# Cross and window attention for four batches: an input load moved up, the rotary tables moved, the window mask in quarters, a limit left out, the last residual split, and a new order of units

## The diff under test

- `load_x(1)` is issued after the loads for the output of the first cross attention and ahead of `wd_loads`; batches 2 and 3 keep their place.
- `rotary_tables()` becomes a unit of its own on VectorE, the sixth of stream Z's first item, and the first P unit no longer calls it. In VectorE's new order it stands behind batch 1's normalised input (unit A1.norm) and ahead of batch 0's third and fourth value tile.
- The mask is written by four 64x64 matmuls of 512 columns for each tile, one for each window half and head half; the table's first entry now masks the earlier window for all rows.
- The limit at -128 and 127 is left out.
- In layer 1 GpSimd adds y (with its bias) to x ahead of time, and VectorE adds the matmul's result straight to x.
- The order strings of all five engines are written anew.

```diff
 "sync":
-        "Z4 U26 Z1 U6 Z2 W1 Z1",
+        "Z4 U32 Z3 W1 Z1",
 "gpsimd":
-        "X3 Z1 X2 P1 X1 P2 Z1 P2 U1 P1 U1 P1 U1 X1 P1 U1 F1 Z1 U1 F1 P1 U1 X1 U1 P1 F1 P1 U1 P1 U1 F2 Z1 F1 U2 P2 U1 "
+        "X4 Z1 X2 P3 Z1 P1 U1 P1 U1 P2 X1 U1 P1 U1 F1 Z1 U1 F1 U1 P1 U1 P2 F1 P1 U1 X1 F1 U1 F1 U1 P1 U2 P1 F1 Z1 P2 "
...
 "tensor":
-        "X3 Z1 X1 V1 X2 V1 X2 V2 X1 Z1 V2 X1 V1 Z1 V2 X1 V2 X1 K3 X1 K19 V1 K2 V1 X1 K1 V1 K1 V2 X1 V1 K1 X1 V2 K1 X1 "
+        "X3 Z1 X1 V1 X2 V1 X1 V1 X1 V1 X1 V1 Z1 V1 X1 V2 Z1 V2 K14 X1 K5 X1 K1 V3 K1 X1 K4 V1 X1 V4 X2 K1 V1 X2 V3 K6 "
...
 "vector":
-        "X5 V2 Z1 X2 Z1 V1 Z2 X2 V1 Z1 X2 V1 X3 V2 X1 V1 X1 V1 Z1 V2 X2 Z1 V1 X2 P1 X3 V1 P1 X2 P3 V1 P2 V1 P1 V1 X1 "
+        "X3 Z1 V1 X2 V1 X2 V1 Z3 X1 Z1 V1 X3 V1 X3 Z1 V2 X1 V1 X1 V2 Z1 V1 X2 Z1 V1 X2 P1 X3 V1 P1 X2 P3 V1 P2 V1 P1 "
...
                     sp.dma_start(dst, src).then_inc(o_in, 16)
+                load_x(1)
                 for dst, src in wd_loads:
...
-                for b in batches[1:]:
+                for b in batches[2:]:
                     load_x(b)
...
                 g.tensor_tensor(yb, yb, b2_row[:, l].unsqueeze(1).to_broadcast([P, TILES, D]), ALU.add).then_inc(plus_ready_l.sem, 1)
+                if l:
+                    xb = x[:, it.batch]
+                    pool.wait_ge(*plus_ready_l(it))
+                    g.tensor_tensor(xb, xb, yb, ALU.add).then_inc(x_plus_ready.sem, 1)
...
-                    masked = mask[:, min(t, 1)].unsqueeze(1).to_broadcast([P, CH, P])
-                    for half in halves:
-                        mm(to[half].rearrange("p (c k) -> p c k", c=CH), ident_b, masked, start=True, stop=False, skip_group_check=True)
+                    for j in halves:
+                        for half, heads in enumerate((lo, hi)):
+                            masked = mask[heads, min(2 * t + j, 1)].unsqueeze(1).to_broadcast([WIN, CH, P])
+                            mm(to[half][j * WIN:(j + 1) * WIN].rearrange("p (c k) -> p c k", c=CH), ident_b[heads, heads], masked,
+                               start=True, stop=False, tile_position=(WIN * half, WIN * j), skip_group_check=True)
...
                     last = v.tensor_scalar(tmp[:, t], src[:, t], r[:, t:t + 1], scale[:, t - first:t - first + 1], ALU.mult, ALU.mult)
-                step(last)
-                for t in some:
-                    last = v.tensor_scalar(tmp[:, t], tmp[:, t], 127.0, -128.0, ALU.min, ALU.max)
                 step(last)
...
                 v.tensor_copy(wt2.rearrange("p c d -> p (c d)"), turned[:, F:2 * F]).then_inc(ps.empty(it, "wturn"), 1)
                 yield
+                rotary_tables()
+                yield
...
                 if it.index == 0:
-                    rotary_tables()
                     dve.wait_ge(wint_ready, 1)
...
-                dve.wait_ge(*plus_ready_l(it))
-                v.tensor_tensor(yb, yb, four(ps.bank(it, "Z")), ALU.add).then_inc(ps.empty(it, "Z"), 1)
+                dve.wait_ge(*(x_plus_ready(it) if l else plus_ready_l(it)))
+                to = x[:, it.batch] if l else yb
+                v.tensor_tensor(to, to, four(ps.bank(it, "Z")), ALU.add).then_inc(ps.empty(it, "Z"), 1)
                 dve.wait_ge(*ps.drained(it, "Z"))
-                if l == 0:
-                    dve.sem_inc(y_ffn.sem, 1)
-                else:
-                    v.tensor_tensor(x[:, it.batch], x[:, it.batch], yb, ALU.add).then_inc(x2_ready.sem, 1)
+                dve.sem_inc((x2_ready if l else y_ffn).sem, 1)
...
-    before_first = (np.arange(P)[:, None] < WIN) & (k < WIN)
+    before_first = k < WIN
```

More of the change, by code:

```diff
@@ L484, in build @@
         plus_ready_l = counter("plus_ready_l", ffn)
+        x_plus_ready = counter("x_plus_ready", [it for it in ffn if it.layer == 1])
         y_ffn = counter("y_ffn", [it for it in ffn if it.layer == 0])
@@ L1148, in integer_step, with rotary_tables @@
                 step(v.tensor_scalar(q_step[:, which, cols], s[:, 0], w_step[:, which, 1:2], None, ALU.mult))
+            def rotary_tables():
+                dve.wait_ge(weights_in, 16 * len(loads))
+                dve.wait_ge(pads_zeroed, 3)
+                for l in layers:
+                    for k in range(2):
+                        for s in range(2):
+                            v.tensor_tensor(rot[l][:, 2 * k + s], rot_const[:, 2 * k + s],
+                                                   qk_scale[:, l, k, s].unsqueeze(1).to_broadcast([P, TILES, LD]), ALU.mult)
             def weight_units(it):
```

## What the kernel has to compute

```
x += cross_attention_0(LN(x), ctx)      # 16 heads of 8, 77 keys, with biases
x += two_layers(LN(x))                  # per layer:
        q,k,v = shift(y) @ wqkv          #   8 heads of 64
        q,k = rotary(l2norm(q)*q_scale), rotary(l2norm(k)*k_scale)
        y += window_attention(q,k,v) @ wo   # 64 queries see their own and the 64 keys before
        h  = LN(shift(y)) @ w1 + b1;  y += (a * gelu(g)) @ w2 + b2
x += cross_attention_1(LN(x), ctx, bias[16,512,77])
x += bitlinear(gelu(bitlinear(x)))      # q = clip(round(x*scale), -128, 127), scale = 127/max|x|
```

## Where the time went without the edit

| | |
|---|---|
| Median of three runs | 757.89 us (753.37 to 759.18) |
| The profiled execution | 759.17 us, span of the profile 757.4 us |
| PE busy | 620.7 us, 82% of the span |
| DVE busy | 558.1 us, 74% |
| ACT busy | 441.3 us, 58% |
| POOL busy | 238.4 us, 31% |
| mean granted clock of TensorE | 0.934 of full speed |

### Profiler output for the unedited kernel

The page is one execution under the profiler, slowest core; times in us unless marked ns, Lnnn a source line. Parts: engine busy times, 40 slices in busy tenths (PEclk is TensorE's granted clock), DMA queues, the critical chain, the costliest instruction groups (busy, mean ns, idle before and its releaser), DMA issues.

```text
span 757.4 us, 16460 instructions
## 1 busy us (share of the span) xinstructions
PE 620.7 (82%) x6368; PEld 424.3 (56%) x6368; DVE 558.1 (74%) x1344; ACT 441.3 (58%) x1083; POOL 238.4 (31%) x153
## 2 busy tenths in 40 slices
PE   5888877879899987688797899849889998899833
PEld 3565544557555763464564656626557676576621
DVE  3829877795878665855756877688787658979986
ACT  2233413674597668278567578557865963952814
POOL 2001221441224423334345135431443423503420
PEclk9899977998999999899999999959999999999975
DMA  8380001000200010020020020001102000000000
GB/s 223 102 183 1 2 0 37 13 3 2 50 1 2 21 31 1 1 49 1 2 49 1 2 48 2 2 0 29 36 2 49 2 2 1 2 1 15 2 15 14
DMA packets 27993, 19.00 MB, mean 25 GB/s; under 512 B 14894, under 2 KB 23692, under 8 KB 27916
## 3 DMA queue, kind: packets, MB, share of 16 engines
q1 hardware_dynamic: 27196, 17.82, 9.9%
q10 hardware_dynamic: 720, 0.13, 0.1%
HBM read 9.56 MB, written 1.05 MB: 14 GB/s over the span
## 4 chain that ended last, share of the span: by engine, by line
PE 45%; DVE 25%; ACT 14%; issue 8%; SPq 4%; POOL 2%; DMA 1%; DVEq 0%; POOLq 0%; ACTq 0%
PE ps L830 6%; PE ps L759 5%; ACT probs_l L1047 4%; PE ps L895 3%; SPq L571 3%; PE ps L710 3%; PE ps L855 3%; PE ps L867 3%; PE ps L918 3%; PE ps L744 3%; PE ps L842 2%; PE ps L885 2%; ACT squares L1030 2%; DVE rot_b L1358 2%; PE ps L925 2%
## 5 line engine op out<-in xcount | busy, mean ns | idle before, releaser
L650 POOL TENSOR_TENSOR probs_l<-probs_l,row_sum_l 128x1024 f32<-128x1024 f32 x32 | 64.2, 2005 | 130.3 <-DVE row_sum_l L1386 120.6
L643 POOL TENSOR_TENSOR rot_a<-rot_a,rot_b 128x1024 f32<-128x1024 f32 x32 | 76.6, 2398 | 74.4 <-DVE rot_b L1358 74.4
L1047 ACT ACTIVATE probs_l<-ps,neg_max_l 128x128 f32<-128x128 f32 x256 | 90.3, 378 | 13.3 <-DVE neg_max_l L1378 13.1
L830 PE MATMUL ps<-wqkv,hT_l 128*128 128x512 f32 x128 | 72.0, 645 | 17.9 <-DVE rot_b L1358 16.6
L1357 DVE TENSOR_TENSOR rot_a<-ps,rot 128x512 f32<-128x512 f32 x64 | 44.0, 687 | 53.4 <-ACT squares L1030 47.3
L1030 ACT ACTIVATE squares<-ps 128x512 f32<-128x512 f32 x64 | 38.7, 604 | 64.2 <-PE ps L830 62.7
L710 PE MATMUL ps<-k_diag,hT 32*128 32x308 f32 x256 | 57.6, 489 | 13.5 <-DVE probs L1225 8.9
L991 ACT ACTIVATE probsT<-ps 128x512 f32<-128x512 f32 (+1 forms) x96 | 47.7, 528 | 31.2 <-PE ps L744 30.9
L980 ACT ACTIVATE probs<-probs 128x1232 f32<-128x1232 f32 x32 | 39.4, 1236 | 35.3 <-DVE probs L1225 22.8
L918 PE MATMUL ps<-hT_f,w 128*128 128x512 f32 x96 | 52.8, 632 | 7.0 <-ACT gelu_g L1080 3.9
L1047 ACT ACTIVATION_READ_ACCUMULATOR probs_l<-ps,neg_max_l 128x1 f32 x256 | 55.7, 218 | 0.0
(11 more groups left out here) (169 smaller groups left out, 1463.9 us busy)
## 6 DMA issues: line engine op xcount, KB each, us to landing
v_win<-v_win SPq DMA_DIRECT2D x56, 128.0 KB, 2.3
score_bias<-fside_1x16xSxS SPq DMA_DIRECT2D x4, 616.0 KB, 8.3
wqkv<-L_ffn_wqkv SPq DMA_DIRECT2D x2, 768.0 KB
x_res<-x SPq DMA_DIRECT2D x4, 256.0 KB
w<-L_ffn_w SPq DMA_DIRECT2D x6, 128.0 KB
out<-x_res SPq DMA_DIRECT2D x3, 256.0 KB, 2.5
rot_a<-L_ffn_w SPq DMA_DIRECT2D x2, 256.0 KB, 4.0
probs_l<-c_rot SPq DMA_DIRECT2D x1, 512.0 KB
```

The costliest lines, as they stand in the source:

```text
L643: g.tensor_tensor(rot_a[:, t], rot_a[:, t], rot_b[:, t % 2], ALU.add).then_inc(rot_added.sem, 1)
L650: g.tensor_tensor(w, w, row_sum_l[:, t].unsqueeze(2).to_broadcast([P, LH, P]), ALU.mult).then_inc(probs_ready.sem, 1)
L830: mm(to, hl[:, tile(t)], wqkv[:, l, k * INNER:(k + 1) * INNER], start=True, stop=True).then_inc(ps.fill(it, "QK", t, k), 1)
L1047: last = a(probs_l[:, t % 2, tile(hd)], ps.bank(it, "S", t, half)[:, tile(c)], ACT.Exp, bias=neg_max_l[:, t, hd:hd + 1], accum_out=row_sum ...
```

## Expected

No engine bounds the whole: TensorE holds 45% of the chain of waits, VectorE 25%. Gains of 7.3 + 2.7 + 4 + 6 + 1 = 21.0 us gave 737 us, range 721 to 753.

## On the chip

New time over old: 0.9691, so faster.

The changed kernel takes 732.97 us (median of four runs, 729.98 to 735.65) where the kernel before, run beside it, takes 757.06: a ratio of 0.9691, with a 95% interval of 0.9662 to 0.9719. That is 24.1 us less; 21.0 were forecast, and 737. The profiled execution took 735.44 us, span 733.5. Before's profiled execution (759.17) is at the slow end of its runs too, so the two traces can be laid side by side.

A forecast was written before the change was run, and what follows sets the result against it.

The forecast's parts named there:

- terms one and two: Early load of batch 1's x and tables moved into VectorE's hole: 10.0 us together, carrying on to the end.
- The early load: VectorE works 5.35 of 18.93 us before batch 1's first scores; loading x earlier gains 7.3 us (0.9 to 13.6).
- the order as such: The engines' rewritten order strings by themselves: taken at nothing, with up to 7 us either way.
- The tables: 2.76 us of VectorE at 73.92 us move from a 90% busy stretch into its hole: 2.7 us (0 to 2.8).
- The mask: Four quarter matmuls take 0.29 us instead of 0.52, saving 0.23 a tile: 4 us taken, 7.4 for all 32.
- The limit: Leaving it out frees 8.7 us of VectorE, mostly chain pieces behind 690 us: 6 us, between 4 and 8.7.
- The last residual: VectorE loses four additions of 0.69 to 1.67 us, GpSimd gains four of 1.27: gain 1 us, between 0 and 4.
- The contention rule: GpSimd shares SBUF ports with VectorE; four new GpSimd additions could cost VectorE up to 3.9 us; left out of the sum.
- The hole did not stay: Rival: warm-ups and tables take the room the early load makes, 0.9 us instead of 10, so 746; chance 0.12.
- The quarters run beside each other: Rival was the mask's four matmuls running one after another: +11.4 us instead of -4, so 752.3; chance 0.07.
- The trade of waits on GpSimd: Rival: probability scalings ahead of a layer 1 rotary addition cost a 12.4 us wait once, so 749.3; chance 0.08.
- The clock did not fall in the middle: Rival was TensorE's clock halving in a full stretch such as 220 to 260 us: 774.6, slower; chance 0.05.

## Looking back

### Why the prediction was right, and where it was not

**What bounds, and the sum.** That the hole behind 40 us is the largest single piece, and that a gain there lasts to the end, held: 8.6 us at the first P copy, where terms one and two said 10.0, and at the end the gain is larger still. The sum of 21.0 measured 24.1 (23.4 by the ratio).

**The early load: the cause was wrong.** The step that failed is the one that gave 7.3 us to the load, and with it the step that took the order as such at nothing. I measured the distance from VectorE's first free moment to the scores, and gave it to the edit that removes the DMA wait. But the same diff moved TensorE's transpose and warm-ups, which brings the scores forward by itself. Measured, the load brings 3.1 us in the old order and none that could be measured in the new one; the order brings 6.5 alone, and 13.6 with the other edits and the tables' place. The forecast came out right because the hole was counted once, under the wrong name. That the sum landed within some 3 us is in part luck: what the order brought, taken at nothing, stood in for the 7.3 that the load did not bring.

**The tables** (2.7): 2.3 by the ratios, not apart from zero, and 1.3 by the two traces. They fill the hole at 44.67 without a wait, as said, but half of their time was taken up again in the stretch that they left: VectorE had more room there than the 90% of the earlier trace rows suggested.

**The mask** (4): 5.1. The step from mask to scores is 0.24 us, not the 0.29 of the estimate, so a tile saves 0.28 and all 32 save 9.0; the chain holds 4.1 us less of mask. The rows of the scores show how long TensorE's weight loads waited without a named cause, before (L855) and after (L862):

```profile
  issue: 14.8, 32
```

```profile
  issue: 0.4, 2
```

Each of the 32 tiles waited 0.46 us (14.8 / 32) ahead of its first 64x64 load, in the tile of the earlier trace rows while the whole mask's own two matmuls ran; behind quarters only two such waits are left. A part moved ahead of the mask, whose own loads now wait 6.4 us in 18 places instead of 4.0 in 10. The Trainium skill, TensorEngine Tiling (Array Packing), section Key Properties, says that a change of the tiling mode drains TensorE, and that different tiles can load and multiply in parallel. Both rows and the 0.24 us agree with it; that the waits are a drain is its reading, the trace names no cause.

**The limit** (6, from 4 to 8.7): 4.6, within the term's ends. **The last residual** (1, from 0 to 4): 3.6, not apart from zero; undone, it gives VectorE 4.3 us of additions to do again, and GpSimd's share shows on the chain once, with 1.04 us. The contention rule that would have taken 3.9 us back did not come due: VectorE's four new additions, with one operand in PSUM, take 685 ns each, GpSimd's 1274, as the bias addition did, and beside them VectorE ran nothing with two large inputs from SBUF. The additions that the split removes did pay, as the kernel with two VectorE additions shows:

```profile
546.59 3.34 POOL L643 TENSOR_TENSOR rot_a<-rot_a,rot_b 128x1024 f32<-128x1024 f32 x1
548.34 2.15 DVE L1417 TENSOR_TENSOR x_res<-x_res,y_res 128x512 f32<-128x512 f32 x1
```

VectorE's addition ends 0.56 us after GpSimd's instruction. The three others that took longer than 0.69 us (0.73 in this kernel, 0.94 and 1.67 before) end 0.53 to 0.55 after the GpSimd instruction beside them, so each looks held until that was done.

**The rivals.** The hole did not stay. The quarters run beside each other. The trade of waits on GpSimd came; the wait for row sums, to the earlier trace rows, grew:

```profile
POOL probs_l L651 <- DVE row_sum_l L1392: 172.2, 27, 21.5
```

The rotary additions that it speaks of lie between the fourth and the fifth P copy, and there the gain shrinks, from 12.9 to 12.0 us: some 0.9, not the 12.4 of the rival, and no wait of VectorE in that stretch ends on GpSimd. The clock did not fall in the middle (1.00 from 220 to 260); from 100 to 120 us it rose from 0.67 to 0.83, from 60 to 100 it fell from 0.98 to 0.91.

**What stays open.** Undone one at a time, mask, limit, residual, load, and order with tables add up to 26.1 us (5.1 + 4.6 + 3.6 - 0.8 + 13.6), near the 23.4. From the other side the order alone gives 6.5 and the edits in the old order 9.8, 16.3 in all. About 7 us appear only when both are there. The tables are not among them, since both of these kernels make them in the first P unit. Four of the kernels give it more sharply. Mask, limit and residual together bring 6.7 us in the old order (0.9959 with the load alone, 0.9871 with all edits), uncertain by 2.1, and 14.5 in the new one (0.9914 with the order alone, 0.9722 with all but the tables' move, so the early load is in it), uncertain by 2.7. In the three stretches between P copies in which the traces of all four have the full clock (third to fourth, fifth to sixth, sixth to seventh) these edits bring 1.7 us in the old order and 2.4 in the new, about the same. Of the spans' difference of 6.2 us, 3.0 lie between the fourth and the fifth copy: there the old order loses 0.6 us by the edits (clock 0.94 without, 0.91 with) and the new one gains 2.4 (0.92 without, 0.94 with). So a part of the 7 may be the granted clock of these executions; one trace of each doesn't settle it.

### What to carry to other kernels

When a wait stands at the head of a strict queue, price what is queued behind it before pricing the wait: moving filler and independent work ahead of it was worth as much here as removing it, and the two gains were one. When a diff changes both the data's arrival and the order that asks for it, give the gain to neither until each has been undone. A saving of many small pieces (mask, limit) came within 1.5 us of what the chain said, less than a price's uncertainty here, but only in the new order; in the old one the same edits brought about half. A new hand-written order can't be taken at nothing.

### What the hardware showed beside that

The granted clock differs from one execution of the same kernel to the next, and the time goes with it. After's four runs: 729.98 us at a mean clock of 0.948 and 730.50 at 0.950; 735.44 at 0.937 and 735.65 at 0.935. The two pairs lie 5.3 us apart, as much as the largest of the smaller edits is worth. The windows show where two executions differ, for one in the middle: from 120 to 240 us after's profiled execution (0.937) and the one with the late load (730.42 us, 0.950) have

```profile
120.00:240.00 120.00, 105.20 (x1227) 72.99 (x1229) 92.33 (x207) 80.02 (x224) 38.11 (x21) 0.96 0.07 16
```

```profile
120.00:240.00 120.00, 105.15 (x1266) 72.91 (x1265) 93.41 (x209) 80.43 (x226) 40.39 (x22) 0.99 0.08 17
```

TensorE is busy alike, 105.2 us. With the clock at either 2.4 or 1.2 GHz, 0.03 less in the mean of 120 us is 7 us more at the half clock (0.03 x 120 / 0.5). Why one execution falls there and the next does not, no run shows.
